# Which engine's DMA queue loads the late weights, and when

## The diff under test

The loop over the late loads leaves SyncE's program, where it stood behind the pack of unit 0. It is now in ScalarE's program, behind ScalarE's part of step `A in 3` (its copy of unit 3's transposed input). It has the same seven transfers in the same order: the mask (32 KB), two halves of `w1` (512 KB each), the router (4 KB), `ln2_w` (0.5 KB), two halves of `w2` (512 KB each).

```diff
@@ block.sync, behind the pack
-                if (s, step, u) == ("A", "pack", 0):
-
-                    for k, pairs in LOADS[LATE_LOADS:]:
-                        for dst, src in pairs:
-                            sp.dma_start(dst, src).then_inc(loaded[k], 16)
@@ block.scalar, behind the part of step "in"
+                if at == ("A", "in", UNITS - 1):
+
+                    for k, pairs in LOADS[LATE_LOADS:]:
+                        for dst, src in pairs:
+                            act.dma_start(dst, src).then_inc(loaded[k], 16)
```

## The computation

```python
x = L0_attn_x                                   # 32 sequences x 256 tokens x 128 channels
x = _layernorm(x + attention_with_rope(x))      # 16 heads of 8, bias on qkv and on proj: stage A
# the second layer:
h = x + causal_attention(layernorm(x, ln1_w))   # 16 heads of 8: stage B
y = h + moe_mlp(layernorm(h, ln2_w), router_w, w1, w2)   # 8 experts of 256, best 2, gelu: stage M
x = _layernorm(x + y)
```

## The kernel as it stood

| what | before |
|---|---|
| time, median of 3 runs | 214.34 us |
| span of the profiled execution, slowest core | 212.4 us (its own time is not listed beside the span) |
| TensorE, VectorE, ScalarE, GpSimd busy over the span | 81%, 78%, 55%, 57% |
| 12 to 20 us: DMA share, GB/s | 0.32, 90 |
| 20 to 30 us: PE, DVE busy; granted TensorE clock; DMA share, GB/s | 7.83, 9.86 us of 10; 0.78; 0.67, 178 |
| 30 to 41 us: the same | 3.23, 1.87 us of 11; 0.56; 0.47, 136 |
| 41 to 60 us: the same | 18.89, 16.96 us of 19; 0.90; 0.27, 73 |
| 60 to 100 us: the same | 39.98, 34.38 us of 40; 1.00; 0.17, 52 |

### Its profile

How to read it: one execution, slowest core, us unless ns; L and a number is a source line. 1 busy time by engine, 2 the same in 40 slices (tenths; PEclk the granted TensorE clock), 3 DMA queues, 4 the chain that set the end, 5 groups by cost and what they waited for, 6 DMA issues and landing times.

```text
span 212.4 us, 4724 instructions; the slowest of 8 cores (207.3 to 212.4 us)
## 1 busy us (share of the span) xinstructions
PE 171.1 (81%) x1833; PEld 121.3 (57%) x1833; DVE 165.9 (78%) x323; ACT 116.4 (55%) x178; POOL 121.1 (57%) x159
## 2 busy tenths in 40 slices
PE   6656832699999999999989999999896698498500
PEld 3433421344564665667757767777786597498400
DVE  4599980379999888896988887683998997987494
ACT  3130200289975887667747667999980647571000
POOL 8479991550722022042743347696747689599862
PEclk9696695579999999999999999999999999999955
DMA  4723873433120112120221300000000000000002
GB/s 96 201 58 95 199 222 85 133 95 79 41 73 8 39 50 67 54 86 15 77 76 54 93 14 2 5 0 3 3 2 3 0 0 5 25 3 0 3 0 74
DMA packets 13288, 11.36 MB, mean 53 GB/s; under 512 B 1937, under 2 KB 11026, under 8 KB 13202
## 3 DMA queue, kind: packets, MB, share of 16 engines
q1 hardware_dynamic: 13266, 11.06, 18.8%
HBM read 7.25 MB, written 3.67 MB: 51 GB/s over the span
## 4 chain that ended last, share of the span: by engine, by line
PE 44%; POOL 15%; DMA 12%; DVE 11%; SPq 8%; ACT 5%; issue 3%; DVEq 0%; POOLq 0%; ACTq 0%
PE psum L664 11%; PE psum L680 11%; POOL tmp L486 9%; PE psum L634 5%; PE psum L637 4%; DMA scratchA1k<-qs 4%; PE psum L562 3%; DVE z L757 3%; PE psum L639 3%; ACT hid_f L554 2%; DMA xin<-in_x 2%; ACT hid L555 2%; SPq L359 2%; POOL hid L445 2%; PE psum L689 2%
## 5 line engine op out<-in xcount | busy, mean ns | idle before, releaser
L539 ACT ACTIVATE pt<-psum 128x1024 f32<-128x1024 f32 (+1 forms) x64 | 56.4, 914 | 24.0 <-PE psum L664 23.2
L836 DVE TENSOR_REDUCE mx<-psum 128x4 bf16<-128x1024 f32 x32 | 37.6, 1219 | 4.9 <-PE psum L634 4.6
L664 PE MATMUL psum<-qp,kz 112*128 112x256 f16 (+1 forms) x256 | 34.8, 268 | 7.5 <-issue 7.5
L838 DVE TENSOR_REDUCE mx<-psum 128x6 bf16<-128x768 f32 x32 | 29.5, 952 | 4.6 <-PE psum L639 4.6
L664 PEld LDWEIGHTS psum<-qp,kz 112*128 112x128 f16 x256 | 22.8, 100 | 17.4 <-issue 10.3
L455 POOL TENSOR_SCALAR_AFFINE_SELECT pt<-pt 128x512 f32<-128x512 f32 x32 | 20.2, 638 | 21.4 <-ACT pt L539 20.9
L680 PE MATMUL psum<-pt,v 128*32 128x256 f32 (+1 forms) x512 | 30.2, 358 | 0.0
L562 PE MATMUL psum<-xs,w1s 128*128 128x256 f16 x192 | 23.3, 273 | 5.9 <-DVE tmp L766 4.8
L466 POOL TENSOR_TENSOR rstd<-ve,halfc 128x2 f32<-128x2 f32 (+1 forms) x11 | 10.0, 906 | 31.6 <-DVE ve L858 28.4
L486 POOL TENSOR_TENSOR tmp<-tmp 128x512 f32<-128x512 f32 (+2 forms) x21 | 21.7, 1035 | 4.9 <-DVE tmp L766 3.5
L634 PE MATMUL psum<-kz,qp 96*128 96x512 f16 x64 | 21.0, 428 | 3.0 <-DMA qp<-scratchA1q 1.9
(11 more groups left out here) (117 smaller groups left out, 269.7 us busy)
## 6 DMA issues: line engine op xcount, KB each, us to landing
hid_f<-in_w SPq DMA_DIRECT2D x2, 512.0 KB, 5.9
tmp<-in_w SPq DMA_DIRECT2D x2, 512.0 KB, 10.2
xin<-in_x SPq DMA_DIRECT2D x4, 128.0 KB, 4.4
kz<-in_max_rows SPq DMA_DIRECT2D x4, 128.0 KB, 3.3
out<-z SPq DMA_DIRECT2D x3, 128.0 KB, 1.9
ropes<-in_rope SPq DMA_DIRECT2D x1, 256.0 KB, 4.6
qp<-mt SPq DMA_DIRECT2D x16, 8.0 KB
pt<-in_w_a SPq DMA_DIRECT2D x1, 192.0 KB, 4.1
```

Of the source, the lines that this page charges most:

```text
L539: act.activation(pt[pt_at[at] % PT_SLOTS][:, :, 0:n], src, ACT.Exp, scale=SCALE).then_inc(a_free, 1)
L664: last = pe.matmul(ps[:, to:to + T - start], kz[u][0:ROWS, j, q, kt * P:(kt + 1) * P], qp[u][0:ROWS, q, start:T], start=True, stop=True)
L836: dve.tensor_reduce(mx[u][:, 0:2, heads], ps[:, :].rearrange("p (t h n) -> p t h n", t=TILES, h=2), AX.X, ALU.max).then_inc(d_free, 1)
L838: dve.tensor_reduce(mx[u][:, :, heads], ps[:, T:2 * BANK].rearrange("p (b h n) -> p b h n", b=3, h=2), AX.X, ALU.max).then_inc(d_free, 1)
```

## On the chip

Change in run time: +1.2%.

| | before | with the change |
|---|---|---|
| time, median of 4 runs | 214.3 us | 216.56 us (216.3 to 217.22) |
| ratio to before, 95% interval | | 1.0121 [1.0089, 1.0153] |
| span of the profiled execution, slowest core | 212.4 us | 214.6 us |

The kernel became 1.2% slower. The slowest core is core 0 before and core 1 with the change, so its rows can differ by some microseconds for that reason alone: before the change, unit 1's maxima start at 37.1 us on one core and at 40.4 on another. All ratios are worked out from undisturbed runs.

A forecast was written before the change was run, and what follows sets the result against it. The prediction took the kernel to be bound by transfers where the change acts. From 214.3 us it took 8.5 saved, added 4.0 of delay and 0.2 lost on the way: 210.0 us, range 206.8 to 212.8.

The forecast's parts named there:

- ScalarE pays for them in an idle gap: On ScalarE, issuing the late loads falls in an idle gap of 10.60 us from 13.0 us on and costs nothing there.
- Unit 0's maxima start 3 to 4 us later: Weights travelling from 13 to about 22 us share engines with unit 0's stow and pack, delaying its maxima 3 to 4 us.
- Saved on the chain: 8.5 us: Before unit 1's maxima: about 0.8 us of issue, 2.3 of a store's 2.76 us issue, 5.4 of another's 8.32 us landing.
- The sum: Saving and delay together: net 4.5 us gained at the start of unit 1's maxima.
- From 41 us on TensorE takes the whole shift along: TensorE, nearly always busy from 41 us on, passes on the whole shift, less 0.2 us lost on the way.
- The way to slower that the prediction named: Unit 0's small stores suffer 5.4 us between the weights, its pack as much again: 216.6 us; slower had chance 0.06.

## Afterwards

### Why the prediction was wrong

The prediction was 210.0 us, within 206.8 to 212.8; measured were 216.56 us. It had the direction wrong.

**The main cause.** The 2.13 MB of late loads now travel from about 14 to 25 us, exactly when unit 0's queries and keys go to scratch memory and back, and they take most of the 16 DMA engines: SyncE's queue had 5.3% of them from 15 to 25 us on the slowest core, and 5 to 15% over the 8 cores. The last query store of unit 0 landed 11.31 us after its issue instead of 2.90 on the slowest cores, and unit 0's maxima started 8.0 us later (27.9 instead of 19.9, medians over the cores). With the same queue, but the loads held back until unit 0's pack had landed, the ratio to before was 1.0008 [0.9974, 1.0043] where the change had 1.0121; with the loads at the early time on SyncE's queue it was 1.0159. So what costs is when the weights travel, not the engine that issues them.

The Trainium skill says the same of the engines in "DMA: Bandwidth & Descriptors", section "Issuing engines are not separate DMA queues": transfers started from different engines run on the same 16 DMA engines and interleave, and spreading them saves only the time to issue. The four runs of queue and time agree: 1 and 1.0008 late, 1.0121 and 1.0159 early.

**"ScalarE pays for them in an idle gap": right.** It issued from 13.14 to 17.88 us, and after a copy that ended at 13.63 it had no other work until 32.84. But SyncE gained nothing by being rid of them: it now waited for unit 0's query stores until 25.89 us, and issued unit 1's first key store at 28.25 us instead of 23.86 (slowest cores).

**"Unit 0's maxima start 3 to 4 us later": this step failed first.** They started 8.0 us later. Of this, 6.3 us are the stores (the query load behind them was issued at 23.6 instead of 17.3, medians) and 1.7 us the pack. The estimate let the two queues share the engines and named no share. On the slowest core they shared them 83.8% to 5.3%, and the stores landed at 25.87 us, at about the end of the weights. Even with half of the bytes on ScalarE's queue the delay was 4.8 us.

**"Saved on the chain: 8.5 us": this step failed too.** Unit 1's key stores did land faster, in 2.5 and 3.3 us instead of 9.0 and 8.3 (slowest cores). But the way from unit 0's first maxima to unit 1's got shorter by only 5.5 us (12.5 instead of 18.0, medians). Before, two things ran side by side there: the weights' transfers with unit 1's stores behind them, and 9 us of VectorE's work on unit 0's maxima. Taking away one left the other. VectorE's work alone needs 9 to 10 us, and SyncE held unit 1's pack back for 4.9 us until the first negated maxima were there, with the stores long landed. Of the two, the work on unit 0's maxima is the limit: with unit 1's pack issued ahead of the first negated maxima the way still took 12.0 us. The prediction had named the order on SyncE and VectorE's full load, and still counted the whole 8.5 us.

**The sum.** 8.0 late less 5.5 saved is 2.5 us at the start of unit 1's maxima, where -4.5 was predicted; 4.0 us of the error is the delay and 3.0 the saving. "From 41 us on TensorE takes the whole shift along" held for the change itself: the shift was 3.0 us when unit 0's attention ended (medians; 1.3 on the slowest cores) and 2.3 us in the time. It doesn't hold as a rule. With unit 1's pack issued first its maxima started 2.7 us late, and the ratio was 1.0012. With only half of the bytes moved they started 0.3 us early, and the ratio was 1.0062.

**The way to slower that the prediction named** was the one that happened in its first half: the small stores suffered between the weights. It put 5.4 us on stores and 5.4 on the pack, measured were 6.3 and 1.7. That its 216.6 us meets the measured time is chance, since it kept the 8.5 us that weren't saved.

**What can hide the delay.** With the change and unit 1's pack issued ahead of the first negated maxima, the ratio was 1.0012 [0.9973, 1.005], though unit 0's maxima were as late as with the change (28.6 us). This doesn't show that the pack's order is the cause of the loss. From the start of unit 1's maxima to the end of unit 0's attention this run took 15.2 us, the change 16.2 and the kernel before 16.4 (medians), so it saved something that the kernel before spends too. Just ahead of that stretch TensorE waits for unit 1's pack, and early in it its clock can be low: from 43 to 45 us it was at 0.50 to 0.52, the 1.2 GHz level, on three of the 8 cores before; at 0.50 to 0.62 on seven with the change; at 1.00 on all with the pack issued first. Before the change, unit 0's attention ended at 56.6 to 57.1 us on the three cores and at 52.9 to 54.0 on the others. But unit 1's maxima also start later on the three, so the traces don't separate the wait from the clock. With half of the bytes moved, most of the 0.6% of loss arose later, at a place that stays open.

### What to carry to other kernels

A bulk load that isn't needed soon belongs behind a step that has compute to cover it; here, unit 0's maxima gave 9 us of cover, and a load 6 us earlier met the small stores and loads of unit 0, for which TensorE and VectorE were waiting. Moving it to an idle engine's queue frees only the issuing engine. When two waits overlap, count what remains of the second before booking the first as a gain.

### What the runs showed of the hardware

Two queues with work at once didn't get equal parts. With the change, beside transfers of 512 KB in rows of 4 KB, a queue with stores of 512 B rows moved 318 packets and 0.16 MB in 10 us on the slowest core, the other 891 packets and 2.10 MB; a store that lands in 2.9 us without them took 11.3 there and 7 or more on every core. In the Trainium skill, "DMA: Bandwidth & Descriptors", section "Queues, rings and completion order" has each DMA engine take turns between queues packet by packet. Turns of one packet each, counted as the profile counts packets, don't agree with this trace: from 15 to 17 us, with work in both queues, it has 26 packets of the one and 102 of the other. Large rows cut to 512 B helped the stores in part: the load behind them was issued at 21.5 us instead of 23.6 (medians), at a higher cost to the pack, 7.36 us instead of 4.02 on the slowest cores. How the turns are taken stays open.

Transfers in the same queue ahead of the weights were held up less, and those behind them were held up as well: with the weights on SyncE's queue at the early time, unit 0's third query store landed within 6.4 us at most on the slowest core, and its query load took 9.08 us behind 2.13 MB of weights, and 2.5 us without them.
